# Five context batches a head in a cross-attention kernel, with the copy and the reciprocals one slot later

### Which function is being tuned?

```python
lin = lambda x, W, A, B: x @ W + 2.0 * (x @ A @ B)
q, k, v = lin(x, Wq, Aq, Bq), lin(ctx, Wk, Ak, Bk), lin(ctx, Wv, Av, Bv)   # to heads; k, v repeated 4 times
scores = einsum('bhqd,bhtd->bhqt', q, k) / sqrt(32)
context = einsum('bhqt,bhtd->bhqd', softmax(scores), v)
out = x + lin(context, Wo, Ao, Bo)
```

### Which lines change?

`CONTEXTS` and `BLOCKS` are laid out anew, over slots 5, 8, 10, 13 and 16 (so 0 and 3 of the next head); the second pairs of first-pass scores move to slots 1, 6 and 11; the copy, the three reciprocal steps and the high part are each one slot later. In the slot right behind a batch the first pair of first-pass scores is issued ahead of the second-pass scores. Behind the last slot of the last head a batch of slot 13 is worked off, then that of slot 16.

```diff
@@ -64,7 +64,7 @@
 HEAD = 23
 
 KEY_ORDER = (NT - 1, *range(NT - 1))
-EXTRA_PAIRS = (3, 6, 9)
+EXTRA_PAIRS = (1, 6, 11)
 assert NT + len(EXTRA_PAIRS) == PAIRS
 RUNS = ((1, 2, 5, 8), (3, 4, 6, 9), (7, 10, 11))
 SINGLES = (0, 12)
@@ -84,8 +84,9 @@
     return "added", run, 1 + sum(t not in BY_DMA for _, t in ADD_ORDER[:ADD_ORDER.index((run, tile))])
 
 
-CONTEXTS = {5: (0, 1, 2, 3), 8: (4, 5, 6), 11: (7, 8, 9), NT + 2: (10, 11, 12)}
-BLOCKS = {8: ((None, 0),), NT + 2: ((0, None), (1, None), (None, 12), (2, None))}
+CONTEXTS = {5: (0, 1, 2), 8: (3, 4, 5, 6), 10: (7, 8), NT: (9, 10, 11), NT + 3: (12,)}
+BLOCKS = {10: ((None, 0),), NT: ((0, None),), NT + 3: ((None, 12), (1, None), (2, None))}
+BATCH_SLOTS = {at % NT for at in (*CONTEXTS, *BLOCKS)}
 BLOCK_ORDER = [block for at in sorted(BLOCKS) for block in BLOCKS[at]]
 RUN_BLOCK = {run: i for i, (run, _) in enumerate(BLOCK_ORDER) if run is not None}
 SINGLE_BLOCK = {tile: i for i, (_, tile) in enumerate(BLOCK_ORDER) if tile is not None}
@@ -94,10 +95,10 @@
 assert sorted([*SUMMED, *SINGLES]) == list(range(NT)) and sorted(SINGLE_BLOCK) == sorted(SINGLES)
 assert sorted(RUN_BLOCK) == list(range(len(RUNS)))
 
-COPY_SLOT = 2
-RECIP_SLOTS = (3, 4, 5)
+COPY_SLOT = 3
+RECIP_SLOTS = (4, 5, 6)
 DIVIDE_BEHIND, LOW_BEHIND = 5, 9
-HIGH_SLOT = 8
+HIGH_SLOT = 9
 MAX_SLOTS = (8, 8, 10, 10)
 NSB = 3
 
@@ -1016,11 +1017,16 @@
                     if n == 0 and t < len(V_STEPS):
                         for k in V_STEPS[t]:
                             values_of(NT - 1, k)
+                    behind_batch = (t - 1) % NT in BATCH_SLOTS
+                    if behind_batch:
+                        for p in ahead[:1]:
+                            first_scores(p)
                     second_scores(n, t, 0)
                     if t % 2:
                         second_scores(n, t, 1)
-                    for p in ahead[:1]:
-                        first_scores(p)
+                    if not behind_batch:
+                        for p in ahead[:1]:
+                            first_scores(p)
                     for k, u in O_AT.get((n, t), ()):
                         o_product(u, k)
                     if t % 2 == 0:
@@ -1030,13 +1036,14 @@
                     if n >= 1:
                         batch(n - 1, t + NT)
                     batch(n, t)
-            for t in CONTEXTS[NT + 2]:
+            batch(NKV - 1, NT)
+            for t in CONTEXTS[NT + 3]:
                 context_tile(NKV - 1, t)
-            for which in BLOCKS[NT + 2][:-1]:
+            for which in BLOCKS[NT + 3][:-1]:
                 denominators(NKV - 1, which)
             for u in range(UN):
                 o_product(u, O_TILES)
-            denominators(NKV - 1, BLOCKS[NT + 2][-1])
+            denominators(NKV - 1, BLOCKS[NT + 3][-1])
 
             def o_lora(u):
                 qt, nn = divmod(u, H // BANK)
```

### Where does the old version spend its time?

One profiled execution on the slowest core, in us unless ns is written; L12 is line 12 of the kernel. 1 busy time (PEld: TensorE's weight loads), 2 busy tenths in 40 slices (PEclk: granted clock), 3 DMA queues, 4 the chain that ended last, 5 costly groups with the idle time before them and its releaser, 6 DMA issues.

```text
span 335.2 us, 6048 instructions; the slowest of 8 cores (330.4 to 335.2 us)
## 1 busy us (share of the span) xinstructions
PE 309.5 (92%) x2404; PEld 233.1 (70%) x2404; DVE 202.0 (60%) x273; ACT 193.7 (58%) x368; POOL 137.4 (41%) x106
## 2 busy tenths in 40 slices
PE   2979989999969999999999999999999999899996
PEld 2969978999959987565566566565665655566674
DVE  1569892406927997676675857758667664530053
ACT  3375772427711136685784766866867856955620
POOL 2000531011500113574576386475465745836610
PEclk9999999999997999999999999999999999999999
DMA  6998969997093000493791981972985806935833
GB/s 146 277 319 211 258 194 242 250 258 214 3 211 71 0 0 2 84 195 97 133 212 28 171 188 34 191 166 55 174 238 125 160 0 128 197 119 98 154 125 127
DMA packets 22635, 49.07 MB, mean 146 GB/s; under 512 B 2768, under 2 KB 12496, under 8 KB 22608
## 3 DMA queue, kind: packets, MB, share of 16 engines
q1 hardware_dynamic: 18000, 31.92, 35.9%
q0 software_dynamic: 4608, 16.78, 26.9%
HBM read 23.82 MB, written 3.15 MB: 80 GB/s over the span
## 4 chain that ended last, share of the span: by engine, by line
PE 72%; DMA 9%; DVE 8%; ACT 3%; issue 3%; POOL 2%; SPq 1%; ACTq 0%; POOLq 0%
PE bank L964 15%; PE bank L950 15%; PE first L937 14%; PE first L997 7%; DMA wq_raw<-in_wq 5%; PE bank L859 5%; DVE part_max L715 4%; PE bank L849 4%; PE bank L978 4%; PE first L859 3%; PE bank L861 2%; DMA k_stack<-keys 2%; POOL chunk L425 2%; PE first L849 2%; DMA ctx_raw<-in_ctxT 2%
## 5 line engine op out<-in xcount | busy, mean ns | idle before, releaser
L715 DVE TENSOR_REDUCE part_max<-first 128x1 f32<-128x804 f32 x128 | 121.6, 982 | 33.3 <-PE first L937 32.4
L596 ACT ACTIVATE probs<-bank 128x512 f32<-128x512 f32 (+1 forms) x208 | 112.9, 597 | 38.6 <-PE bank L950 35.9
L937 PE MATMUL first<-k_stack,q_stack 96*128 96x402 f32 x256 | 69.4, 360 | 10.1 <-DVE part_max L715 6.2
L950 PE MATMUL bank<-q_stack,k_stack 128*128 128x512 f32 (+1 forms) x208 | 75.0, 418 | 1.2 <-ACT probs L596 1.2
L451 POOL TENSOR_TENSOR run_sum<-probs 128x1024 f32<-128x1024 f32 x24 | 59.6, 2485 | 35.7 <-ACT probs L596 23.7
L937 PEld LDWEIGHTS first<-k_stack,q_stack 96*128 96x128 f32 x256 | 45.1, 191 | 26.1 <-DVE part_max L715 13.8
L964 PE MATMUL bank<-probs,values 128*32 128x256 f32 (+1 forms) x832 | 51.5, 383 | 0.0
L950 PEld LDWEIGHTS bank<-q_stack,k_stack 128*128 128x128 f32 (+1 forms) x208 | 37.1, 185 | 20.6 <-issue 10.3
L449 POOL DMA_DIRECT2D run_sum<-probs x32 | 28.0, 876 | 41.0 <-DMA run_sum<-probs 27.6
L964 PEld LDWEIGHTS bank<-probs,values 128*32 128x32 f32 (+1 forms) x832 | 23.7, 109 | 22.2 <-ACT probs L596 8.1
L418 POOL TENSOR_TENSOR values<-v_parts 128x256 f32<-128x256 f32 (+1 forms) x13 | 9.6, 735 | 65.2 <-ACT v_parts L536 65.2
(11 more groups left out here) (85 smaller groups left out, 333.5 us busy)
## 6 DMA issues: line engine op xcount, KB each, us to landing
run_sum<-probs POOLq DMA_DIRECT2D x32, 512.0 KB, 5.3
k_stack<-keys SPq DMA_DIRECT2D x24, 201.0 KB, 4.4
wq_raw<-in_wq SPq DMA_DIRECT2D x7, 512.0 KB, 9.6
ctx_raw<-in_ctxT SPq DMA_DIRECT2D x16, 192.0 KB, 8.0
q_stack<-q_scr SPq DMA_DIRECT2D x24, 128.0 KB, 3.9
wo_raw<-in_wo SPq DMA_DIRECT2D x5, 512.0 KB, 5.2
wq_raw<-in_wkv SPq DMA_DIRECT2D x8, 256.0 KB, 5.0
ctx_raw<-in_ctxT SPq DMA_DIRECT2D x16, 128.0 KB, 4.9
```

The lines of the kernel that those rows point to most:

```text
L596: nc.scalar.activation(probs[0:rows, t, h * BANK:(h + 1) * BANK], second[j % NSB][0:rows, :], ACT.Exp, scale=SCALE).then_inc(exp_done, 1)
L715: nc.vector.tensor_reduce(part_max[:, u, half:half + 1], first[:, 2 * half:2 * half + 2, 0:CH], AX.XY, ALU.max).then_inc(first_read, 1)
L937: last = nc.tensor.matmul(first[:, c, 0:CH], q_stack[n % NS][0:S3, u * P:(u + 1) * P], k_stack[n % NS][0:S3, c * CH:(c + 1) * CH], start=T ...
L950: nc.tensor.matmul(second[j % NSB][0:rows_of(kt), :], k_stack[n % NS][:, kt * P:kt * P + rows_of(kt)], q_stack[n % NS][:, h * BANK:(h + 1) ...
```

### What were the times without the change?

| | |
|---|---|
| time, median of 3 (range) | 334.48 us (333.84 to 336.5) |
| the profiled execution: time, span of its slowest core | 337.33 us, 335.2 us |
| granted TensorE clock, mean of the cores | 0.993 to 1.000 |
| busy: TensorE, VectorE, ScalarE, GpSimd | 309.5, 202.0, 193.7, 137.4 us |
| chain that ended last, by engine | PE 72%, DMA 9%, DVE 8%, ACT 3%, issue 3% |

### What was predicted before the run?

It took the loop to be bound by bursts, with no engine saturated. Removing nearly all of TensorE's 1.09 us visible idle, about 1.0 to 1.1 us in six heads, would save 6.5 us, giving 328 us, between 323 and 334.

### What happened to the run time?

The kernel now needs 0.94% less time.

The changed kernel takes 0.9906 of the time before (95% interval 0.9881 to 0.9931): 332.54 us against 334.62 us in the medians of the same session. It is faster, by 3.1 us by the ratio (0.0094 x 334.62) and by 2.1 us between the medians, where 6.5 us were forecast.

A forecast was written before the change was run, and what follows sets the result against it.

The forecast's parts named there:

- the order: Behind a batch: pair-first order gives VectorE its work two matmuls sooner; no separate gain in us was given.
- lose time to each other behind a batch: Heads 1 to 6: both consumers run dry while TensorE works through a batch, and afterwards TensorE waits for them.
- the length of the 3.2 us batch: Slot 2 of the next head: largest batch, 1.43 us of contexts plus 1.77 us of denominators, to be split.
- the chain that holds TensorE: Behind the largest batch: copy waits for batch, transpose for copy, maximum for transpose; TensorE gets the pair 2.09 us later.
- 3.0 us a head of VectorE's time: Heads of the attention: VectorE loses about 21.1 / 7 = 3.0 us a head to the copy behind the largest batch.
- None of that work goes away: Contexts and denominators: the work stays, spread over new batches of 1.43, 1.91, 1.40, 1.87 and 1.81 us.
- its way to slower: Each head: a fifth batch with its refill costs some 0.7 us more than it saves, giving 339 us; slower 0.12.
- the visible idle: TensorE, heads 1 to 6: 23.54 - 22.44 idle, stated as 1.09 us a head, goes nearly whole, 6.5 us in six heads.
- the last head and the end gain nothing: Last head and end: output products already fill TensorE and keep their work, so nothing is gained there.

The follow-up runs named there:

- light consumers: Both kernels, from head 1 on: maxima over a third of each pair's columns, exponentials of a quarter of each bank's; 323.32 us before, 323.85 us changed.

### Why was the prediction right in its direction and wrong in its cause and its size?

The main cause of the gain is the order. With the first-pass pair ahead of the second-pass scores behind each of the old four batches, and nothing else changed, a head fell from 23.54 to 23.24 us, and in the whole changed kernel it takes 23.24. With the old order put back in the changed kernel a head took 23.84 us, and the kernel 1.0029 of the time before. The new layout of the batches and second pairs brought heads 1 to 5 nothing on balance.

- Forecast was a gain of 6.5 us, to 328 us, between 323 and 334. A gain came, of 3.1 us by the ratio 0.9906, to 332.54 us. At 0.94% it lies in "within 1%", which had a chance of 0.22, and not in "faster by over 1%" with 0.66. That the sign came out is in part luck: the new layout, on which the forecast builds, is slower by itself (1.0029 with the old order), and the gain came from the order, which the forecast names in half a sentence.
- The forecast said that TensorE and its two consumers lose time to each other behind a batch. Right: with two thirds of the maxima's columns and three quarters of the exponentials' left out, a head of the kernel before took 21.48 us, so at least 2.06 of its 23.54 us were such waits.
- It took the length of the 3.2 us batch, which the change splits, for the cause of the wait behind it. This step failed: with the new batches and the old order the visible wait for VectorE was 0.48 us behind a batch of 1.44 us and 0.49 behind one of 1.87, as the 0.50 us behind the 3.2 us batch before. Behind these batches two pairs are issued one behind the other, so the third pair waits for the maximum of the first (0.98 us), however long VectorE was dry. That wait follows from when the first pair is issued.
- It took the copy, its transpose and the maximum behind it for the chain that holds TensorE, with 2.09 us from the batch to the pair and 3.0 us a head of VectorE's time. In the old order this failed too: TensorE issues other matmuls in most of the 2.09 us and waits 0.50 visibly, and VectorE's idle time cost nothing. With copy, reciprocals and high part alone a slot later the old kernel took 1.0008 of its time, and VectorE waited 3.13 us for the pair instead. In the change the copy does not even move against its batch: batch and copy both go from slot 2 to slot 3. Only with the pair first does the copy hold the wait behind the long batch.
- "None of that work goes away" left out what a further batch adds. With light consumers a head of the changed kernel takes 21.69 us, of the kernel before 21.48; without the 0.25 and 0.39 us of waits that these still hold it is 21.44 and 21.09 (an estimate from the starts of the matmuls). So the fifth batch costs TensorE some 0.35 us a head. The forecast had a dearer batch only in its way to slower.
- The term that was mis-sized is the visible idle: 1.09 us a head was expected to go nearly whole and to shorten six heads by as much. It fell to 0.35 us, by 0.74, but five heads became 0.30 us shorter and the sixth, in which output products run too, 0.06. TensorE's busy time rose from 22.44 to 22.91 us for the same matmuls. Busy was not work: with light consumers the same matmuls of the kernel before count 21.48 us. Waits of 0.1 to 0.2 us between matmuls are covered by the record of the matmul before. By the own times above, the waits for consumers fell by 0.65 us a head, from 2.45 to 1.80, and TensorE's own time rose by 0.35. The smaller batches with the old order left 2.40 us of waits, and the old batches with the pair first 23.24 - 21.09 = 2.15: the new layout saves waits only together with the order, and pays as much for its fifth batch.
- The Trainium skill says in "Perfetto Trace Analysis", in the section "Identifying the Most-Contended Engine", that matmul busy share is no good measure of the distance to the limit; this trace agrees, with 22.44, 22.91 and 21.48 us for one set of matmuls. The Trainium skill also says there, in the section "Tensor Engine Instruction (MATMUL, LD_WEIGHTS)", that the profiler estimates the end of a matmul; the trace of the kernel with the order alone fits that, with 0.40 us from a second-pass matmul to a pair where 0.23 is usual, and no idle shown.
- What was not forecast: 0.85 us in head 0, where the order alone also gives 20.87 against 21.70 us. At the end 0.71 us are gained in head 7, of which 0.44 is given back behind its last scores, as a context tile more is left to be worked off there. Both come with the new layout, as they stand in the changed kernel with the old order too (25.66 and 18.86 us). That the last head and the end gain nothing was nearly right: 0.27 us.

Open remains what the smaller batches and the new positions of the second pairs do apart from each other; they were not tried alone.

### What carries over to other kernels?

Where a producer feeds two engines through few buffers and breaks off for batches, look at which engine ends the wait behind a batch, and issue its work first there; then look whether the other engine has become the one that is waited for. Before a batch is split, see whether the wait grows with its length, which two batches of different length in one trace tell at once. Each batch has a price of its own, so measure the producer's floor with light consumers before its idle time is counted as what there is to gain. That floor can hold waits too, and so does TensorE's busy time: compare start to start, for the same instructions.

### What did the runs show of the hardware?

A batch has a fixed price on TensorE in this kernel. Four context tiles and one took these times in the chain of the changed kernel (start us, us, engine, tile, line):

```profile
207.40 1.86 PE bank L965 x32
...
221.48 0.57 PE bank L965 x8
```

That is 0.43 us for each tile and 0.14 us once. Counted by starts, the four tiles take 1.86 us as well, from 207.33 to the pair behind them at 209.19. Around the 3.2 us batch of the kernel before with the pair first, TensorE's order of time on core 1 reads:

```profile
191.53 0.40 PE L951 MATMUL bank<-q_stack,k_stack 128*128 128x512 f32 x1
191.76 0.53 PE L938 MATMUL first<-k_stack,q_stack 96*128 96x402 f32 x2
192.13 0.40 PE L951 MATMUL bank<-q_stack,k_stack 128*128 128x512 f32 x1
192.46 1.50 PE L965 MATMUL bank<-probs,values 128*32 128x256 f32 x24
```

From a second-pass matmul to a pair it is 191.76 - 191.53 = 0.23 us, to the batch 192.46 - 192.13 = 0.33; a pair takes 192.13 - 191.76 = 0.37 us, and the pair behind this batch 196.09 - 195.62 = 0.47. None of it is shown as idle. It is no wait for the consumers: with light consumers the step into a batch takes 0.32 us (187.76 to 188.08) in the kernel before and the pair behind a batch 0.47 (187.61 to 188.08) in the changed one, both on core 6. By start to start that makes 0.14 + 0.10 + 0.10, some 0.34 us for a batch. The heads of four and five batches with light consumers, 21.48 and 21.69 us, differ by 0.21 us as they stand and by some 0.35 without the 0.39 and 0.25 us of waits that they still hold.
